# Two gated transformer layers on one core: nine of 24 weight splits on VectorE, group 0's attention batch by batch, a new written order

## The chip, the cores and the metric

One core of a Trainium2 chip. The number that counts is device microseconds of one launch. The engines are TensorE (PE, with its weight loads shown apart as PEld), VectorE (DVE), ScalarE (ACT), GpSimd (POOL) and SyncE (SP), which here only starts DMAs. Each engine runs its own instruction list in order; they meet at semaphores.

## The reference

The input x has 16 batches of 128 tokens and 256 channels, the context ctx the same shape. Four sublayers follow one another, each a residual with a tanh gate in front and a layernorm inside:

```
x = x + tanh(g_xattn[0]) * wkv(w, u, layernorm(x), ctx)            # a scan over the 128 tokens
x = x + tanh(g_ffn[0])   * sign_ffn(layernorm(x))                  # relu(h @ sign(up)) @ sign(down), 1024 hidden
x = x + tanh(g_xattn[1]) * attention(layernorm(x), [ctx, own k/v]) # 256 keys per query, one head of 256
x = x + tanh(g_ffn[1])   * moe(layernorm(x))                       # one shared and 7 routed experts, top 3
```

An expert is `(silu(x @ w1) * (x @ wg)) @ w2` with 256x256 weights; all eight are computed for every token and the three chosen ones weighted.

## The kernel before, in words

The 16 batches are worked in eight groups of two, group 0 to 7. Layernorms keep tokens on the partitions; a transpose through TensorE (an identity as second operand) turns them for the products. All products that need precision are done in three parts: an operand is split into a rounded part "hi" and a remainder "lo", and hi by hi, hi by lo and lo by hi are summed in PSUM. For the 24 expert weights (eight experts, three each) ScalarE makes the rounded part (`moe_hi`) and GpSimd the remainder by a subtraction (`moe_lo`, L830), all during the first 80 us.

One block of 12 matmuls in the last sublayer is one expert's first product (`h1`), second (`h2`) or third (`out`), 24 blocks a group. While TensorE works at a group's experts, the first three sublayers of the next group are put between the blocks, as side work. Groups 0 and 1 are different: group 0's first three sublayers have no expert work beside them, and a part of group 1's is put beside those.

The order is written out: the table `AT` gives every operation of every group a tick, and each engine walks the ticks and issues what is due on it. Within an engine nothing overtakes. A semaphore counts each step's end (`wait_ge`), so an operation that is placed early on its engine but whose inputs are late holds back all that stands behind it.

Names that matter, in the order of group 0: `ktr` transposes the first layernorm's output, `exp_a` and `exp_b` take exponentials, `q_scan` and `p_scan` are the two scans on VectorE, `eav`, `ebv`, `num` products and a sum on GpSimd, `den_inv` four reciprocals, `ytr` and `x1` end the first sublayer. `stat`, `mv`, `var`, `rstd`, `shift`, `norm` with a number 0 to 3 are a layernorm: statistics and mean/variance on VectorE, adding epsilon (L784), the power -0.5 (L788) and one product (L792) on GpSimd, the normalised rows on ScalarE (L638). `ltr` is the transpose behind it, L451. `up` (four pairs), `relu`, `hid_hi`, `hid_lo`, `dn` are the second sublayer, `qkv`, `score`, `max`, `expp`, `ptr` (transpose of the probabilities), `pt_copy`, `pv`, `att_copy`, `wo`, `x3` the third. Nearly all products share line L457, copies on ScalarE share L633.

PSUM has eight banks: `side` 0 to 2 for the side work, `h1_0`, `h1_1`, `h2_0`, `h2_1` for the experts' first two products, `expert_out`. Groups 0 and 1 use the expert banks too, as no expert needs them yet. Tile names in a profile leave the bank number out: "h" is any of the four.

## Time and profile before

| | |
|---|---|
| median of 3 runs | 503.63 us (503.46 to 505.12) |
| the profiled execution | 501.74 us, of which its span 500.0 us |
| TensorE busy | 451.9 us, 90% of the span |
| VectorE, ScalarE, GpSimd busy | 313.1, 238.9, 235.4 us |

The span runs from the first to the last instruction; 1.74 us of the profiled execution lie around it. Busy times are sums over the whole span, and say nothing of where an engine had to wait; the slices and windows by time do. In the first 80 us or so TensorE is partly idle, from then on it is busy in every slice, so the two stretches are read apart.

### The profile page before, as it was taken

What the parts mean: (1) busy time and instruction counts of PE and PEld (TensorE: products, weight loads), DVE (VectorE), ACT (ScalarE), POOL (GpSimd) and SP (SyncE); (2) the same over time, 40 slices, a digit from 0 to 9 for tenths busy, and PEclk for the clock granted to TensorE, in tenths of its full rate; (3) what the DMA queues carried; (4) which work ended last, traced back from release to release, by engine and by line L of the source; (5) the groups of instructions that cost most, each with busy time, mean ns of one, the idle gap of its engine ahead of it and who ended that gap; (6) DMA issues with size and microseconds to landing.
All of it is one profiled execution on the core that took longest, in us unless ns stands there. A gap on an engine that the chain in (4) does not pass through costs nothing.

```text
span 500.0 us, 9797 instructions
## 1 busy us (share of the span) xinstructions
PE 451.9 (90%) x3616; PEld 441.8 (88%) x3616; DVE 313.1 (63%) x696; ACT 238.9 (48%) x492; POOL 235.4 (47%) x270
## 2 busy tenths in 40 slices
PE   0054779999999999999999999999999999999996
PEld 0053658999999999999999999999999999999996
DVE  3839535974489528975488547854585647455654
ACT  2686446445545453355544555435553543432321
POOL 2698997534463255335353445415551433122332
PEclk9998799999999999999999999999999999999999
DMA  5993020030002000021002000010000000000000
GB/s 149 338 344 96 22 63 1 1 86 2 1 21 64 23 1 24 1 64 23 22 1 65 22 1 22 7 59 2 22 1 22 22 2 23 1 1 1 22 1 22
DMA packets 26783, 20.84 MB, mean 42 GB/s; under 512 B 2928, under 2 KB 26736, under 8 KB 26736
## 3 DMA queue, kind: packets, MB, share of 16 engines
q1 hardware_dynamic: 26736, 20.21, 13.5%
q8 instruction: 29, 0.48, 0.4%
q14 instruction: 18, 0.15, 0.1%
HBM read 18.11 MB, written 2.10 MB: 40 GB/s over the span
## 4 chain that ended last, share of the span: by engine, by line
PE 87%; POOL 4%; DVE 3%; issue 2%; ACT 1%; DMA 1%; SPq 1%; DVEq 0%; ACTq 0%; POOLq 0%
PE h L457 38%; PE side L457 25%; PE expert_out L457 20%; POOL moe_lo L830 3%; PE side L451 3%; DMA up_sign_raw<-in_upT_in 1%; PE side L481 1%; PE side L563 1%; DVE q_state L954 1%; POOL rstd L788 0%; ACT hid_lo_raw L709 0%; PE expert_out L593 0%; DVE down_row L919 0%; DVE x L1096 0%; POOL ea L839 0%
## 5 line engine op out<-in xcount | busy, mean ns | idle before, releaser
L855 POOL TENSOR_TENSOR gated_lo<-gated_lo_raw,gated_hi 128x512 fp32r<-128x512 f32 x64 | 83.1, 1298 | 140.0 <-ACT gated_hi L633 140.0
L1096 DVE SCALAR_TENSOR_TENSOR x<-expert_out,wgt,x 128x256 f32<-128x256 f32 x112 | 48.9, 479 | 71.5 <-PE expert_out L457 70.9
L457 PE MATMUL h<-xmh,moe_hi 128*128 128x256 f32 x512 | 85.9, 290 | 0.0
L457 PE MATMUL h<-xml,moe_hi 128*128 128x256 f32 x512 | 82.2, 283 | 0.0
L457 PE MATMUL h<-xmh,moe_lo 128*128 128x256 f32 x512 | 82.1, 283 | 0.0
L457 PEld LDWEIGHTS h<-xmh,moe_hi 128*128 128x128 f32 x512 | 70.4, 191 | 0.7
L457 PEld LDWEIGHTS h<-xml,moe_hi 128*128 128x128 f32 x512 | 70.6, 192 | 0.0
L773 ACT ACTIVATE gated_lo_raw<-h 128x512 f32<-128x512 f32 x64 | 38.3, 599 | 67.5 <-PE h L457 41.2
L457 PEld LDWEIGHTS h<-xmh,moe_lo 128*128 128x128 f32 x512 | 70.3, 191 | 0.0
L633 ACT ACTIVATE gated_hi<-gated_lo_raw 128x512 fp32r<-128x512 f32 x66 | 41.5, 629 | 45.6 <-DVE gated_lo_raw L1081 44.2
L1081 DVE TENSOR_TENSOR gated_lo_raw<-gated_lo_raw,h 128x512 f32<-128x512 f32 x64 | 43.6, 682 | 25.2 <-PE h L457 24.0
L1076 DVE SCALAR_TENSOR_TENSOR gated_lo_raw<-gated_lo_raw,h 128x512 f32<-128x512 f32 x64 | 43.5, 680 | 22.0 <-ACT gated_lo_raw L773 21.8
L852 POOL TENSOR_TENSOR hid_lo<-hid_lo_raw,hid_hi 128x512 fp32r<-128x512 f32 x28 | 36.2, 1292 | 35.4 <-ACT hid_hi L633 34.5
L457 PE MATMUL expert_out<-moe_hi,gated_hi 128*128 128x256 f32 x256 | 43.1, 291 | 1.1 <-DVE x L1096 1.1
L457 PE MATMUL expert_out<-moe_hi,gated_lo 128*128 128x256 f32 x256 | 41.1, 283 | 0.0
L457 PE MATMUL expert_out<-moe_lo,gated_hi 128*128 128x256 f32 x256 | 41.1, 283 | 0.0
L457 PEld LDWEIGHTS expert_out<-moe_hi,gated_hi 128*128 128x128 f32 x256 | 35.4, 190 | 1.5 <-ACT gated_hi L633 1.2
L457 PEld LDWEIGHTS expert_out<-moe_hi,gated_lo 128*128 128x128 f32 x256 | 35.3, 191 | 0.0
L457 PEld LDWEIGHTS expert_out<-moe_lo,gated_hi 128*128 128x128 f32 x256 | 35.2, 191 | 0.0
L830 POOL TENSOR_TENSOR moe_lo<-moe_lo_raw,moe_hi 128x512 fp32r<-128x512 f32 x24 | 32.0, 1359 | 0.0
L709 ACT ACTIVATE hid_lo_raw<-side,up_col 128x256 f32<-128x256 f32 x48 | 20.1, 470 | 21.9 <-PE side L457 21.9
L954 DVE RECIPROCAL q_state<-q_state 128x128 f32<-128x128 f32 x32 | 28.8, 924 | 0.0
(196 smaller groups left out, 815.3 us busy)
## 6 DMA issues: line engine op xcount, KB each, us to landing
moe_lo_raw<-in_W SPq DMA_DIRECT2D x14, 256.0 KB, 6.5
xw<-in_x SPq DMA_DIRECT2D x8, 256.0 KB, 2.9
vT<-in_ctxT_in SPq DMA_DIRECT2D x16, 128.0 KB, 2.5
keys<-in_ctxT_in SPq DMA_DIRECT2D x16, 128.0 KB, 2.4
values<-in_ctx_in SPq DMA_DIRECT2D x8, 256.0 KB, 2.7
out<-x SPq DMA_DIRECT2D x8, 256.0 KB, 2.1
moe_lo_raw<-in_Wg SPq DMA_DIRECT2D x7, 256.0 KB, 6.3
up_sign_raw<-in_upT_in SPq DMA_DIRECT2D x4, 256.0 KB, 5.3
```

What stands on the lines that cost most here:

```text
L451: last = nc.tensor.transpose(dst[:, (c * G + b) * P:(c * G + b + 1) * P], src[:, b, c * P:(c + 1) * P], ident[:])
L457: last = nc.tensor.matmul(dst, a, b, start=(part == 0 and i == 0), stop=(part == parts - 1 and i == len(steps) - 1), skip_group_check=True)
L633: nc.scalar.activation(dst, src, ACT.Copy, scale=scale).then_inc(s[done], 1)
L709: last = nc.scalar.activation(hidden(n)[2][:, k * N:(k + 1) * N], up_bank(f, p)[:, k * N:(k + 1) * N], ACT.Relu, scale=up_col[:, 2 * p + k ...
L773: nc.scalar.activation(act_buf[:, n % 2], bank_h1[n % 2][:], ACT.Tanh, scale=-0.5).then_inc(s["tanhed"], 1)
L830: nc.gpsimd.tensor_tensor(moe_lo[:, e, i], moe_raw[:, e, i], f32(moe_hi[:, e, i]), ALU.subtract).then_inc(s["moe_lo_done"], 1)
L852: nc.gpsimd.tensor_tensor(lo, raw, f32(hi), ALU.subtract).then_inc(s["hid_lo_done"], 1)
L855: nc.gpsimd.tensor_tensor(gated_lo[:, n % 2], act_buf[:, n % 2], f32(gated_hi[:, n % 2]), ALU.subtract).then_inc(s["glo_done"], 1)
L954: nc.vector.reciprocal(part, part).then_inc(s["den_inv"], 1)
L1076: nc.vector.scalar_tensor_tensor(act_buf[:, n % 2], act_buf[:, n % 2], 1.0, bank_h1[n % 2][:], ALU.add, ALU.mult).then_inc(s["act_done"], 1)
L1081: nc.vector.tensor_tensor(act_buf[:, n % 2], act_buf[:, n % 2], bank_h2[n % 2][:], ALU.mult).then_inc(s["gated_done"], 1)
L1096: last = nc.vector.scalar_tensor_tensor(x23[g % 2][:, b], bank_out[:, b * D:(b + 1) * D], wgt[:, b, e - 1:e], x23[g % 2][:, b], ALU.mult, ...
```

## The change

- **Nine splits.** Of the 24 remainders of the expert weights GpSimd keeps the first 15 (experts 0 to 4). The last nine (`moe_lo_b`) are subtracted on VectorE. What waits for a remainder on TensorE waits for the one or the other counter.
- **Epsilon.** The addition of epsilon in each layernorm goes from GpSimd (L784, which goes away) to VectorE, behind the variance, in 32 places. The tile `eps` goes.
- **Batch by batch.** In group 0's attention each of the seven steps is issued for batch 0 and for batch 1 apart, with ticks of their own (`score0`, `max0`, ...). Batch 1 has banks of its own: its scores and its weighted values in `h1_0`, its turned probabilities and its output product in `h1_1`. In the other groups the same functions work on both batches at once; the counters count batches there too, and the turned probabilities lie in the bank by batch, then by half.
- **Transposes.** A transpose of a layernorm's output starts with batch 0, as soon as that is normalised.
- **Four banks.** Group 0's four `up` pairs write four banks (`h1_0`, `h1_1`, `side2`, `side0`) in place of two by turns.
- **New order.** Every entry of `AT` is new. The order of SyncE's loads changes little: the four up weights are loaded ahead of the gates.

The core of the diff; of the table the first line of a few entries only.

```diff
@@ table AT, and piece count @@
+OWN_PIECES = 15
-    "moe_lo": (87, 111, 117, 121, 130, 136, 141, 147, 151, 156, 168, 194, 197, 200, 206, 214, 217, 223, 227, 238,
...
+    "moe_lo": (105, 111, 115, 143, 147, 151, 160, 165, 173, 178, 183, 187, 192, 200, 208),
...
+    "moe_lo_b": (213, 220, 234, 237, 241, 246, 252, 255, 267),
-    "up": (122, 126, 131, 133, 247, 251, 254, 259, 404, 413, 425, 442, 585, 592, 600, 615, 774, 781, 791, 808, 947,
...
+    "up": (116, 119, 122, 125, 247, 251, 259, 264, 411, 430, 435, 447, 596, 606, 615, 625, 780, 788, 800, 808, 946,
...
+    "score0": (186, 190),
+    "pv0": (206, 211),
+    "wo0": (216, 222),
@@ banks and buffers @@
         def up_bank(f, p):
-            return bank_h1[p % 2] if f <= second else side[2]
+            if f == 0:
+                return (bank_h1[0], bank_h1[1], side[2], side[0])[p]
+        def split_through(eng, n):
+            if n < OWN_PIECES:
+                wait(eng, "moe_lo_done", n + 1)
+            else:
+                wait(eng, "moe_lo_b_done", n - OWN_PIECES + 1)
+        def score_bank(f, b):
+            return bank_h1[0][:, 0:2 * T] if f == 0 and b == 1 else side[2][:, b * 2 * T:(b + 1) * 2 * T]
+        def turned_bank(f, b):
+            return bank_h1[1] if f == 0 and b == 1 else side[1]
+        def attended_bank(f, b):
+            return bank_h1[0] if f == 0 and b == 1 else side[0]
@@ TensorE @@
-            def transpose4(dst, src):
-                for c in range(C):
-                    for b in range(G):
+            def transpose4(dst, src, ready=None):
+                for b in range(G):
+                    if ready:
+                        pe.wait_ge(s[ready[0]], G * ready[1] + b + 1)
+                    for c in range(C):
+            def score(f, batches):
+                for b in batches:
+                    pe.wait_ge(s["qc"], f + 1)
+                    pe.wait_ge(s["kc"], f + 1)
+                    pe.wait_ge(s["ld_keys"], 16 * C * (f + 1))
+                    accumulate([(score_bank(f, b), query(f)[:, c, b * P:(b + 1) * P], keys[:, :, c, b]) for c in range(C)],
+                               0, 1).then_inc(s["score"], 1)
+            def turn_prob(f, batches):
+                for b in batches:
+                    pe.wait_ge(s["expp"], G * f + b + 1)
+                    if f == 0:
+                        pe.wait_ge(s["kc"], 1)
+                    if second <= f < NG - 1:
+                        pe.wait_ge(s["x1_ready"], f + 2)
+                    for part in range(2):
+                        last = nc.tensor.transpose(turned_bank(f, b)[:, (b * 2 + part) * P:(b * 2 + part + 1) * P], prob[:, b, part], ident[:])
+                    last.then_inc(s["ptr"], 1)
+            def weigh(f, batches):
+                for b in batches:
+                    pe.wait_ge(s["pt_copied"], G * f + b + 1)
+                    pe.wait_ge(s["vc"], f + 1)
+                    pe.wait_ge(s["ld_vals"], 16 * (f + 1))
+                    for c in range(C):
+                        last = accumulate([(attended_bank(f, b)[:, c * N + b * P:c * N + (b + 1) * P], values[:, part, b, c * P:(c + 1) * P],
+                                            prob_t(f)[:, part, b]) for part in range(2)], 0, 1)
+                    last.then_inc(s["pv_done"], 1)
+            def project(f, batches):
+                for b in batches:
+                    pe.wait_ge(s["att_copied"], G * f + b + 1)
+                    if f == 0:
+                        pe.wait_ge(s["wo_ready"], 1)
+                    accumulate([(turned_bank(f, b)[:, b * D:(b + 1) * D], att_t(f)[:, d, b * P:(b + 1) * P], wo[:, d]) for d in range(C)],
+                               0, 1).then_inc(s["wo_done"], 1)
-                    if f <= second:
-                        relu_through(pe, n - 2)
+                    if f == 0:
+                        if p >= 2:
+                            pe.wait_ge(s["x1l"], 1)
+                    elif f == second:
+                        relu_through(pe, n - 4 if p < 2 else n - 2)
+                        if p == 0:
+                            pe.wait_ge(s["att_copied"], G)
+                        if p == 1:
+                            pe.wait_ge(s["x3_ready"], G)
                     elif p > 0:
                         relu_through(pe, n - 1)
                     elif f > second:
-                        pe.wait_ge(s["moe_lo_done"], 3 * e + 1)
+                        split_through(pe, 3 * e + 0)
@@ ScalarE @@
-                act.wait_ge(s[f"scaling{i}"], 3 * g + 3)
+                act.wait_ge(s[f"scaling{i}"], 2 * g + 2)
                 for b in range(G):
-                    last = nc.scalar.activation(dst[:, b], src[:, b], ACT.Identity, scale=rstd[i][:, 3, b:b + 1],
-                                                bias=rstd[i][:, 2, b:b + 1])
-                last.then_inc(s[f"norm{i}"], 1)
+                    nc.scalar.activation(dst[:, b], src[:, b], ACT.Identity, scale=rstd[i][:, 3, b:b + 1],
+                                         bias=rstd[i][:, 2, b:b + 1]).then_inc(s[f"norm{i}"], 1)
+            def exponent(f, batches):
+                for b in batches:
+                    act.wait_ge(s["maxed"], G * f + b + 1)
+                    wait(act, "rowinv", f)
+                    nc.scalar.activation(prob[:, b].rearrange("p k t -> p (k t)"), score_bank(f, b), ACT.Exp,
+                                         bias=row_max[:, b:b + 1], accum_out=row_sum[:, b:b + 1]).then_inc(s["expp"], 1)
+            def prob_copy(f, batches):
+                act.wait_ge(s["v_done"], f + 1)
+                if len(batches) == G:
+                    act.wait_ge(s["ptr"], G * f + G)
+                    last = nc.scalar.activation(prob_t(f).rearrange("p k b t -> p b k t"),
+                                                side[1][:].rearrange("p (b k t) -> p b k t", b=G, k=2), ACT.Copy)
+                    last.then_inc(s["pt_copied"], G)
+                else:
+                    for b in batches:
+                        act.wait_ge(s["ptr"], G * f + b + 1)
+                        copy(prob_t(f)[:, :, b], turned_bank(f, b)[:, b * 2 * P:(b + 1) * 2 * P].rearrange("p (k t) -> p k t", k=2), "pt_copied")
+            def att_copy(f, batches):
+                if len(batches) == G:
+                    act.wait_ge(s["pv_done"], G * f + G)
+                    nc.scalar.activation(flat(att_t(f)), side[0][:], ACT.Copy).then_inc(s["att_copied"], G)
+                else:
+                    for b in batches:
+                        act.wait_ge(s["pv_done"], G * f + b + 1)
+                        copy(att_t(f)[:, :, b * P:(b + 1) * P], halves(attended_bank(f, b)[:])[:, :, b * P:(b + 1) * P], "att_copied")
@@ GpSimd @@
-            def add_eps(i, g):
-                pool.wait_ge(s[f"moments{i}"], 2 * g + 2)
-                wait(pool, f"norm{i}", g)
-                nc.gpsimd.tensor_tensor(rstd[i][:, 0], mv[i][:, :, 1], eps[:], ALU.add).then_inc(s[f"scaling{i}"], 1)
             def power(i, g):
-                pool.wait_ge(s[f"scaling{i}"], 3 * g + 1)
+                pool.wait_ge(s[f"moments{i}"], 3 * g + 3)
@@ VectorE @@
-                dve.wait_ge(s[f"moments{i}"], 2 * g + 1)
-                wait(dve, f"scaling{i}", 3 * g)
+                dve.wait_ge(s[f"moments{i}"], 3 * g + 1)
+                wait(dve, f"scaling{i}", 2 * g)
                 if g == 0:
                     dve.wait_ge(s["consts"], 1)
                 nc.vector.memset(scratch[:, i:i + 1], 0.0)
                 for b in range(G):
                     last = nc.vector.bn_aggr(mv[i][:, b, 0:2], stat[i][:, b])
                 last.then_inc(s[f"moments{i}"], 1)
+                dve.wait_ge(s[f"moments{i}"], 3 * g + 2)
+                nc.vector.tensor_scalar(rstd[i][:, 0], mv[i][:, :, 1], EPS, None, ALU.add).then_inc(s[f"moments{i}"], 1)
+            def row_maximum(f, batches):
+                wait(dve, "expp", G * f)
+                if len(batches) == G:
+                    dve.wait_ge(s["score"], G * f + G)
+                    nc.vector.tensor_reduce(row_max[:], side[2][:].rearrange("p (b k) -> p b k", b=G), AX_X, ALU.max,
+                                            negate=True).then_inc(s["maxed"], G)
+                else:
+                    for b in batches:
+                        dve.wait_ge(s["score"], G * f + b + 1)
+                        nc.vector.tensor_reduce(row_max[:, b:b + 1], score_bank(f, b), AX_X, ALU.max,
+                                                negate=True).then_inc(s["maxed"], 1)
+            def add_attended(f, batches):
+                for b in batches:
+                    dve.wait_ge(s["wo_done"], G * f + batches[-1] + 1)
+                    dve.wait_ge(s["rowinv"], f + 1)
+                    nc.vector.scalar_tensor_tensor(x23[f % 2][:, b], turned_bank(f, b)[:, b * D:(b + 1) * D], row_inv[:, b:b + 1],
+                                                   x23[f % 2][:, b], ALU.mult, ALU.add).then_inc(s["x3_ready"], 1)
+                for i in due("moe_lo_b", tick):
+                    n = OWN_PIECES + i
+                    e, k = divmod(n, 3)
+                    dve.wait_ge(s["moe_hi_done"], n + 1)
+                    lower(moe_lo[:, e, k], moe_raw[:, e, k], f32(moe_hi[:, e, k]), "moe_lo_b_done")
```

How the order of three places moved. GpSimd, between the ramp of group 1's first layernorm and group 0's third layernorm (`rstd_2`); `moe_lo` is a split, `rstd_w` group 2's first layernorm. Before:

```order
L835 TENSOR_TENSOR p_state<-p_state,ramp 128x512
L830 TENSOR_TENSOR moe_lo<-moe_lo_raw,moe_hi 128x512 x6
L839 TENSOR_TENSOR ea<-ea,vT 128x512
L784 TENSOR_TENSOR rstd_w<-mv_w,eps 128x2
L830 TENSOR_TENSOR moe_lo<-moe_lo_raw,moe_hi 128x512
L784 TENSOR_TENSOR rstd_2<-mv_2,eps 128x2
L788 TENSOR_TENSOR rstd_2<-rstd_2,minus_half 128x2
L792 TENSOR_TENSOR rstd_2<-mv_2,rstd_2 128x4
```
Now:

```order
L908 TENSOR_TENSOR p_state<-p_state,ramp 128x512
L903 TENSOR_TENSOR moe_lo<-moe_lo_raw,moe_hi 128x512 x3
L916 TENSOR_TENSOR eb<-eb,vT 128x512
L912 TENSOR_TENSOR ea<-ea,vT 128x512
L903 TENSOR_TENSOR moe_lo<-moe_lo_raw,moe_hi 128x512 x3
L864 TENSOR_TENSOR rstd_2<-rstd_2,minus_half 128x2
L868 TENSOR_TENSOR rstd_2<-mv_2,rstd_2 128x4
```
Between the ramp and `rstd_2` stand six splits where seven stood, in two threes with `eb` and `ea` of group 1 between them. The additions of epsilon are gone, and group 2's first layernorm begins elsewhere.

TensorE, from group 0's scores to its output product (`wo`); `ea` is `ytr` of group 1, `xn2` the probabilities. Before:

```order
L457 MATMUL side2<-keys,gated_hi_raw 128x256 x4
L481 MATMUL h2_1<-ident,ea 128x128 x4
L563 MATMUL side1<-ident,xn2 128x128 x4
L457 MATMUL side0<-gated_lo_raw,values 128x128 x8
L457 MATMUL side1<-wo,gated_lo_raw 128x256 x4
```
Now:

```order
L481 MATMUL side2<-keys,gated_hi_raw 128x256 x2
L481 MATMUL h1_0<-keys,gated_hi_raw 128x256 x2
L542 MATMUL h2_1<-ident,ea 128x128 x4
L507 MATMUL side1<-ident,xn2 128x128 x2
L507 MATMUL h1_1<-ident,xn2 128x128 x2
L481 MATMUL side0<-gated_lo_raw,values 128x128 x4
L481 MATMUL h1_0<-gated_lo_raw,values 128x128 x4
L481 MATMUL side1<-wo,gated_lo_raw 128x256 x2
L481 MATMUL h1_1<-wo,gated_lo_raw 128x256 x2
```
Each step is two rows, one for a batch, on different banks.

ScalarE, from group 0's fourth layernorm (`xn2<-x23_0`) to group 1's last `hid_hi`. Before:

```order
L638 ACTIVATE xn2<-x23_0,rstd_3 128x256 x2
L709 ACTIVATE hid_lo_raw<-h1_0,up_col 128x256 x2
L633 ACTIVATE xmh<-side0 128x512
L633 ACTIVATE hid_hi<-hid_lo_raw 128x512
L709 ACTIVATE hid_lo_raw<-h1_1,up_col 128x256 x2
L633 ACTIVATE hid_hi<-hid_lo_raw 128x512
L680 ACTIVATE ea<-side0,chan 128x256 x2
L633 ACTIVATE cmp<-expert_out 8x256
L689 ACTIVATE eb<-side0,chan 128x256 x2
```
Now:

```order
L694 ACTIVATE xn2<-x23_0,rstd_3 128x256 x2
L689 ACTIVATE moe_hi<-moe_lo_raw 128x512
L689 ACTIVATE xmh<-side0 128x512
L689 ACTIVATE moe_hi<-moe_lo_raw 128x512 x2
L792 ACTIVATE hid_lo_raw<-h1_0,up_col 128x256 x2
L792 ACTIVATE hid_lo_raw<-h1_1,up_col 128x256 x2
L689 ACTIVATE hid_hi<-hid_lo_raw 128x512 x2
L689 ACTIVATE moe_hi<-moe_lo_raw 128x512
L689 ACTIVATE cmp<-expert_out 8x256
L763 ACTIVATE ea<-side0,chan 128x256 x2
L772 ACTIVATE eb<-side0,chan 128x256 x2
L792 ACTIVATE hid_lo_raw<-h1_0,up_col 128x256 x2
```
Before, two of group 1's four `relu` stood ahead of the fourth layernorm; now all four stand behind it, and four splits (`moe_hi`) stand in this stretch (the fourth `relu` and the last two `hid_hi` follow the last row).

## Rows read from the trace of the kernel before

**Rows 1.** the page, part 1: busy time, share of span, instructions

```profile
PE 451.9 (90%) x3616; PEld 441.8 (88%) x3616; DVE 313.1 (63%) x696; ACT 238.9 (48%) x492; POOL 235.4 (47%) x270
```

**Rows 2.** windows: us, busy time (count) of PE, PEld, DVE, ACT, POOL; clock, DMA

```profile
45.00:52.00 7.00, 0.01 (x1) 0.01 (x1) 5.78 (x14) 3.01 (x7) 6.57 (x8) 0.64 0.00 1
...
84.00:494.00 410.00, 409.76 (x3351) 404.41 (x3350) 265.14 (x597) 189.36 (x391) 170.21 (x183) 1.00 0.07 19
```

**Rows 3.** waits of PE after 84 us: us in total, times, longest

```profile
PE expert_out L457 <- DVE x L1096: 1.1, 1, 1.1
```

**Rows 4.** chain of waits, 0 to 130 us: start, us, what

```profile
6.14 6.56 DMA up_sign_raw<-in_upT_in
...
34.63 8.88 POOL moe_lo L830 x6
...
49.04 1.50 POOL rstd L788
...
93.54 1.44 PE h L457 x12
```

**Rows 5.** timeline of TensorE: start, us, line, out<-in, count [idle before <-releaser]

```profile
32.10 1.20 PE L457 MATMUL h<-xh,up_sign 128*128 128x256 f32 x4 [0.78 <-ACT xh L633]
...
51.99 1.11 PE L451 MATMUL side<-ident,xn 128*128 128x128 f32 x4 [7.13 <-ACT xn L638]
...
59.73 1.89 PE L457 MATMUL side<-keys,gated_hi_raw 128*128 128x256 f32 x8
...
64.80 2.05 PE L457 MATMUL side<-gated_lo_raw,values 128*128 128x128 f32 x16 [0.69 <-ACT gated_lo_raw L633]
...
83.99 0.28 PE L593 MATMUL expert_out<-ident,cmp 8*128 8x8 f32 x2
```

**Rows 6.** timeline of ScalarE

```profile
19.86 1.67 ACT L633 ACTIVATE att_hi<-att_lo_raw 128x512 fp32r<-128x512 f32 x3 [0.83 <-DMA att_lo_raw<-in_wvT_in]
...
37.47 0.82 ACT L709 ACTIVATE gated_lo_raw<-h,up_col 128x256 f32<-128x256 f32 x2
...
41.55 5.30 ACT L633 ACTIVATE moe_hi<-moe_lo_raw 128x512 fp32r<-128x512 f32 x10
...
50.84 1.09 ACT L638 ACTIVATE xn<-x,rstd 128x256 f32<-128x256 f32 x2 [3.99 <-POOL rstd L792]
...
62.38 0.47 ACT L740 ACTIVATE xn<-side,row_max 128x256 f32<-128x256 f32 x1 [1.84 <-DVE row_max L1005]
...
75.75 1.10 ACT L638 ACTIVATE xn<-x,rstd 128x256 f32<-128x256 f32 x2 [0.22 <-POOL rstd L792]
```

**Rows 7.** timeline of GpSimd

```profile
21.62 4.16 POOL L826 TENSOR_TENSOR att_lo<-att_lo_raw,att_hi 128x512 fp32r<-128x512 f32 x3
...
73.46 0.69 POOL L788 TENSOR_TENSOR rstd<-rstd,minus_half 128x2 f32<-128x2 f32 x1
...
74.23 1.28 POOL L852 TENSOR_TENSOR hid_lo<-hid_lo_raw,hid_hi 128x512 fp32r<-128x512 f32 x1
```

**Rows 8.** timeline of VectorE

```profile
14.80 1.23 DVE L944 TENSOR_TENSOR_SCAN q_state<-decay,ea 128x512 f32<-128x512 f32 x1 [4.82 <-ACT ea L680]
...
36.76 2.66 DVE L877 TENSOR_TENSOR hid_lo<-hid_lo_raw,hid_hi 128x512 fp32r<-128x512 f32 x2
...
45.28 0.65 DVE L994 TENSOR_TENSOR x<-side,down_row 128x512 f32<-128x512 f32 x1
...
48.02 0.15 DVE L873 BATCH_NORM_AGGREGATE mv<-stat 128x2 f32<-128x6 f32 x1
...
53.77 0.69 DVE L877 TENSOR_TENSOR gated_lo<-side,gated_hi 128x512 fp32r<-128x512 f32 x1 [2.88 <-ACT gated_hi L633]
...
61.65 0.69 DVE L1005 TENSOR_REDUCE row_max<-side 128x2 f32<-128x512 f32 x1 [2.13 <-PE side L457]
...
69.57 0.88 DVE L1014 SCALAR_TENSOR_TENSOR x<-side,row_inv,x 128x256 f32<-128x256 f32 x2 [2.50 <-PE side L457]
```

**Rows 9.** the page, part 5: reciprocals; busy us, mean ns | idle before

```profile
L954 DVE RECIPROCAL q_state<-q_state 128x128 f32<-128x128 f32 x32 | 28.8, 924 | 0.0
```

370 lines of the change are left out of this document (176 added, 194 removed), and 104 rows, old and new, of the table AT.

## Prediction

> **What bounds the kernel now.** Three views, from the whole to the stretch. The page's first part has TensorE busy for 90% of the span [rows 1]. The windows split that: from 84 to 494 us TensorE is busy for 409.76 of 410 us, and 42.2 of its 451.9 busy us lie elsewhere, so of the first 84 us about half are idle [rows 1, 2]. The list of waits has one entry behind 84 us, 1.1 us ahead of the very last product [rows 3]. So behind 84 us the time is the work of TensorE itself, which the change leaves as it is: the same products, an expert's block of 12 in 1.44 us [rows 4]. What can be won lies in front, and is measured by where TensorE gets its last unhidden input: the end of group 1's last `dn`, at 83.99 us (the small transposes behind it) [rows 5]. From there on blocks follow without a gap.
>
> The chain of waits says what the first 84 us consist of: the up weights' load, six splits in a row on GpSimd, a power on GpSimd of 1.50 us, then TensorE [rows 4]. It is a relay of single steps between engines; any step that stands behind a split of GpSimd waits for it.
>
> **The change along this chain.** I follow it from point to point, old time first, all in the profiled execution.
>
> *First up product, 32.10 us [rows 5].* The up weights come ahead of the gates now. The load that ended the wait at 12.70 us (6.14 + 6.56 [rows 4]) is issued some 1.5 us sooner, so the first sublayer's exponentials and scans are sooner by at least that. That much is hidden: the attention weights' rounded parts still start at 19.86, when their load lands [rows 6], and GpSimd's three remainders (4.16 us [rows 7]) can't start before 20.4. Behind them: one short remainder (0.2, estimated from its size), two layernorms' power and product at 0.7 + 0.2 (the power is 0.69; between the end of the row behind it, 75.51, and the layernorm at 75.75 lie 0.24 for the product [rows 6, 7]) with handovers, to 26.9. ScalarE: group 1's normalisation 25.9 to 27.0 (1.09 [rows 6]), one split 0.53 (ten in 5.30 [rows 6]), group 0's to 28.6. TensorE: group 1's transpose stands ahead of group 0's now, and waits for the ramp (1.3) to 28.3; two transposes at 1.11 [rows 5], a copy of 0.6: **31.2**. Won: 0.9.
>
> *Second layernorm, 50.84 us [rows 6].* The third pair's relu begins 5.4 us behind the first up product (37.47 against 32.10 [rows 5, 6]). Four products took 1.20 at first [rows 5], 24 would be 7.2; so the two banks held nothing up, and four banks win nothing here. 36.6; relu 0.8, three copies 1.7: 39.1. The last remainder takes 0.69 if GpSimd is quiet, which it is: its next split waits for a rounded part that ScalarE makes behind these copies. 39.8; before, under six splits, two took 2.66 [rows 8]. Two reciprocals of 0.92 [rows 9] stand ahead of the scaling: 41.7. From there to the variance 2.9 (45.28 to 48.17 [rows 8]); the epsilon on VectorE 0.2 to 0.3 (nearest row the 0.15 of the variance [rows 8], and nothing less than none); power and product 0.9; handovers: **46.2**. Won so far: 4.6.
>
> *Scores, 59.73 us [rows 5].* 8.9 us behind the layernorm before. Transposing batch 0 while batch 1 is normalised takes off half of 1.11: **54.5**. Won: 5.2.
>
> *Third residual, 70.45 us (69.57 + 0.88 [rows 8]).* 10.7 us behind the scores' start. Batch 1's way now: both scores 1.89 [rows 5], maximum 0.4, exponential 0.66 (0.47 and the read of its sum) [rows 6], half a turn 0.33, copy 0.4, half of the values' 2.05 [rows 5], a weight split of 0.53 that stands ahead of the copy on ScalarE, copy 0.4, half of the output product 1.0, half of 0.88: 7.1, with ten handovers of 0.1 8.1. The half-size maximum and copy aren't in the trace: between half and all of 0.69 and 0.60 [rows 8], together −0.2 to +0.7. **62.7**. Won: 7.8.
>
> *Fourth layernorm, 75.75 us [rows 6].* 5.3 us behind the residual before, as power and product stood between a split and a remainder on GpSimd (73.46, then 1.28 [rows 7]). GpSimd has finished its 15 splits by about 60 now (the last seven behind the scan's sum at about 50, 1.3 to 1.4 each). Statistics of batch 1, variance, epsilon, power, product: 2.1. ScalarE's list (from 60.6: three splits 1.6, two normalisations 2.0, a copy 0.5) ends at the same time: **64.7**. Won: 11.0.
>
> *End of group 1's last `dn`, 83.99 us.* Here much is given back. Before, group 1's up products were done beside group 0's attention; now they all follow it, and ScalarE issues from the layernorm on without a pause: normalisation 1.0, four splits 2.1, two copies 0.9, four relus 3.0, four exponentials 1.4, four rounded parts 2.1, together 10.5, to 75.2. GpSimd is longer: the exponentials are there at 72.0, the scan takes 1.23 [rows 8], then two products for the scan and two remainders stand in a row at 1.28 [rows 7], 5.1, to 78.4; the last product 0.5: **78.9**. And TensorE has done one block more by then (two experts' first products, not one), 1.44. Won in all: 83.99 − 78.9 + 1.44 = **6.5 us**.
>
> Behind that point the additions of epsilon (some 28 times 0.2 on VectorE) lie beside VectorE's 145 idle us in the 410 [rows 2]; nothing is added on TensorE. Own time 501.74 − 6.5 = 495.2; against the median, which is 1.9 above the profiled execution: 503.63 − 6.5 = **497.1 us**.
>
> *The price of nine splits on VectorE.* A remainder there takes 0.69 when one input comes from PSUM; two with both inputs from SBUF took 1.33 each while GpSimd ran splits (36.76 and 53.77 [rows 8]). Four of the nine stand ahead of what group 1's up products and group 2's transpose need. I take 0.69, as GpSimd has but one ramp there; at 1.33 the sum is 2.6 less.
> The Trainium skill, GPSIMD Engine Reference, section "Specifications", says the two engines share SBUF interfaces, with contention for VectorE's instructions of two SBUF inputs. The trace agrees (1.33 against 0.69). By that rule a split moved to VectorE isn't won twice over, and all nine at 1.33 would cost 5.8 us more of VectorE's time.
>
> **Rivals.**
> - *The clock stays up.* In the pause of 7.13 us ahead of the second layernorm's transpose [rows 5] the granted clock fell from 2.4 to 1.2 GHz (mean 0.64 from 45 to 52 [rows 2]), and that transpose took 1.11. The pause is 6.4 us now (40.4 to 46.8). If the clock holds, 36 products at 0.12 (1.44 / 12 [rows 4]) take 4.3 in place of 5.9 (51.99 to 59.73 less the transpose and 0.75 for a copy and handovers) and the transpose half: 2.1 more, 495.0. For it: the shorter pause. Against: it is shorter by a tenth only. 0.12.
> - *The clock falls once more*, between the attention's end at 62.2 and the up products at 66.6, where TensorE has eight transposes only. Up pairs at half speed delay the first relu by 0.8 and the last by up to 3: 499.6. For it: the fall above. Against: ScalarE, not TensorE, is the bound there. 0.12.
> - *VectorE becomes the bound* behind the third residual: six splits at 1.33, four of them on the way of `xl` and `xml`, and group 2's scan behind them all: 3.9 less won, 501.0. 0.08.
> - *Slower.* Side work of the other groups is placed anew, and a wait on TensorE returns in every group. The place: `wo` has one block (1.44) behind the weighted values as cover. The copy it needs (0.6) can stand behind the next group's normalisation on ScalarE (1.09), and that behind a power that waits for a 1.28 remainder on GpSimd. If late by 1.6 us in six groups: 9.6 lost, 506.7. It decides from 6.5 / 6 = 1.1 us a group. For it: 1.69 is more than 1.44. Against: before, no group showed such a wait [rows 3], and the normalisation has the two blocks ahead for its cover too. 0.10.
>
> **How the numbers follow.** The forecast has 0.58; its own range is 495.0 to 499.5 (handovers, the half-size steps). 0.3% of the time, 1.5 us, is about what a measurement of this kernel can tell from no change. Faster: the forecast, both clock cases and half of the VectorE case, 0.84. Within 0.3%: the other half and the edge of the slower case, 0.06. Slower: 0.10. The range goes from 493.6 (the clock holds and the steps come out short) to 501.5 (VectorE at 1.33); about 0.15 is left out, most of it above.
>
> **What would show it.** TensorE's first up product near 31, scores near 54.5, third residual's end near 62.7, group 1's last `dn` near 79 with two expert blocks done; GpSimd's power behind the second layernorm's variance at 0.7 and not 1.5; batch 1's exponential read from bank `h`; behind 80 us still no wait of TensorE longer than that at the end. The forecast is wrong if TensorE shows waits in the windows behind 90 us, if the last `dn` ends later than 83, or if group 1's part takes longer than the 14 us reckoned from the fourth layernorm.

## The result, and the profile after

The changed kernel takes 496.68 us (median of 4, 496.61 to 497.14) against 503.69 (503.46 to 505.12): 7.0 us less, ratio 0.986 (95% interval 0.9819 to 0.9902). The forecast was 497.1. The number is right; its sum is not. About half of the 7 us comes from something that the sum held to be unchanged, and the term for the head, 6.5 us, was too large: the traces show 2.2. Executions of the kernel before differ among themselves: of the 45 beside the runs below, the ten with a mean granted clock of 0.990 took 501.0 to 502.5 us, the other 35, at 0.976 to 0.986, took 501.9 to 506.9; the changed kernel's ten took 495.5 to 497.1.

The page's first part, busy time of each engine and its share of the span of 494.2 us (profiled execution 496.61), against [rows 1]:

```profile
PE 451.0 (91%) x3616; PEld 439.6 (89%) x3616; DVE 331.1 (67%) x738; ACT 238.2 (48%) x494; POOL 222.2 (45%) x228
```

GpSimd has 13 us less, VectorE 18 more, as nine splits and 32 additions have moved. TensorE, the bound, has the same 3616 products in 0.9 us less.

The timeline of TensorE at the forecast's milestones (start and length in us, line, out<-in, count, idle before and what ended it), against [rows 5]:

```profile
30.65 1.20 PE L481 MATMUL h<-xh,up_sign 128*128 128x256 f32 x4 [0.78 <-ACT xh L689]
...
45.72 1.09 PE L475 MATMUL side<-ident,xn 128*128 128x128 f32 x4 [4.60 <-ACT xn L694]
...
54.21 1.02 PE L481 MATMUL side<-keys,gated_hi_raw 128*128 128x256 f32 x4
...
65.53 0.93 PE L475 MATMUL side<-ident,xn 128*128 128x128 f32 x4 [3.07 <-ACT xn L694]
66.22 1.02 PE L481 MATMUL h<-xh,up_sign 128*128 128x256 f32 x4
...
76.25 0.71 PE L481 MATMUL h<-xmh,moe_hi 128*128 128x256 f32 x4 [1.04 <-issue]
...
80.81 0.74 PE L481 MATMUL h<-down_sign,hid_lo 128*128 128x256 f32 x4 [1.00 <-POOL hid_lo L925]
...
82.05 0.73 PE L481 MATMUL h<-down_sign,hid_lo 128*128 128x256 f32 x4
82.62 0.64 PE L481 MATMUL h<-xmh,moe_hi 128*128 128x256 f32 x4
...
84.97 0.71 PE L481 MATMUL h<-xmh,moe_hi 128*128 128x256 f32 x4 [0.76 <-issue]
```

The second and fourth layernorm on ScalarE, the power on GpSimd and the third residual's second half on VectorE, against [rows 6, 4, 8]:

```profile
44.98 1.09 ACT L694 ACTIVATE xn<-x,rstd 128x256 f32<-128x256 f32 x2 [3.27 <-POOL rstd L868]
...
64.88 1.09 ACT L694 ACTIVATE xn<-x,rstd 128x256 f32<-128x256 f32 x2 [0.93 <-POOL rstd L868]
```

```profile
43.96 0.70 POOL L864 TENSOR_TENSOR rstd<-rstd,minus_half 128x2 f32<-128x2 f32 x1 [0.24 <-DVE rstd L951]
```

```profile
61.30 0.48 DVE L972 SCALAR_TENSOR_TENSOR x<-h,row_inv,x 128x256 f32<-128x256 f32 x1 [0.38 <-PE h L481]
```

The waits of TensorE behind 79 us (us in total, times, longest), against [rows 3]:

```profile
PE expert_out L481 <- DVE x L1192: 1.1, 1, 1.1
PE h L481 <- POOL hid_lo L925: 1.0, 1, 1.0
PE h L481 <- issue: 0.8, 1, 0.8
```

Up to the fourth layernorm the milestones come as forecast. Group 1's last `dn` ends at 82.6, not 78.9, behind a wait of 1.0 for a remainder, and ahead of the fourth block of the experts TensorE waits once more, 0.8. That fourth block is where the two kernels are best compared: from it on TensorE has no gap until the end. It starts at 84.97; before, the second began at 84.21, right behind the last row of [rows 5], and the fourth two blocks of 1.44 [rows 4] and a handover later, at 87.18. The head (all that lies ahead of this block) has won 2.2 us in these two executions.

The rest is in the stretch that was to stay as it is. The same window of both kernels, before first (us, busy time and count of PE, PEld, DVE, ACT, POOL; granted clock, DMA):

```profile
90.00:480.00 390.00, 390.00 (x3189) 384.87 (x3189) 252.75 (x571) 183.50 (x379) 163.12 (x174) 1.00 0.07 20
```

and after:

```profile
90.00:480.00 390.00, 389.99 (x3217) 384.04 (x3216) 259.96 (x587) 183.51 (x380) 160.87 (x151) 1.00 0.07 20
```

TensorE is full in both, at the same granted clock of 1.00, and yet gets 3217 products done where it did 3189: 0.9% more. From the fourth block's start to the last product's end it is 409.3 us before and 405.8 after, 3.5 us. No wait went away there; each product follows a little sooner.

### The profile page after: what moved, and what is told of

The parts are those of the page before. It is cut to its first block, busy times and chain, and to the rows that moved or that the text cites. A ratio compares the mean times of both kernels' runs of the same rounds, so it can differ in the third digit from the quotient of the medians.

```text
span 494.2 us, 9848 instructions
## 1 busy us (share of the span) xinstructions
PE 451.0 (91%) x3616; PEld 439.6 (89%) x3616; DVE 331.1 (67%) x738; ACT 238.2 (48%) x494; POOL 222.2 (45%) x228
## 4 chain that ended last, share of the span: by engine, by line
PE 88%; POOL 3%; SPq 2%; DVE 2%; issue 1%; DMA 1%; ACT 1%; DVEq 0%; ACTq 0%; POOLq 0%
PE h L481 39%; PE side L481 25%; PE expert_out L481 19%; PE side L475 3%; DMA att_lo_raw<-in_wvT_in 1%; POOL hid_lo L925 1%; POOL att_lo L899 1%; SPq L454 1%; PE side L507 1%; PE side L542 1%; POOL rstd_w L864 0%; SPq L451 0%; POOL rstd L864 0%; ACT xn L694 0%; DVE q_state L1049 0%
## 5 line engine op out<-in xcount | busy, mean ns | idle before, releaser
L928 POOL TENSOR_TENSOR gated_lo<-gated_lo_raw,gated_hi 128x512 fp32r<-128x512 f32 x64 | 86.3, 1348 | 128.7 <-ACT gated_hi L689 128.7
L481 PE MATMUL h<-xmh,moe_hi 128*128 128x256 f32 x512 | 84.8, 288 | 1.8 <-issue 1.8
L481 PEld LDWEIGHTS h<-xml,moe_hi 128*128 128x128 f32 x512 | 69.5, 189 | 0.0
L925 POOL TENSOR_TENSOR hid_lo<-hid_lo_raw,hid_hi 128x512 fp32r<-128x512 f32 x28 | 37.4, 1339 | 39.4 <-ACT hid_hi L689 38.7
L864 POOL TENSOR_TENSOR rstd<-rstd,minus_half 128x2 f32<-128x2 f32 x24 | 18.2, 760 | 58.7 <-DVE rstd L951 58.5
```

The lines of the kernel that those rows point to most:

```text
L481: last = nc.tensor.matmul(dst, a, b, start=(part == 0 and i == 0), stop=(part == parts - 1 and i == len(steps) - 1), skip_group_check=True)
L864: nc.gpsimd.tensor_tensor(rstd[i][:, 1], rstd[i][:, 0], minus_half[:], ALU.pow).then_inc(s[f"scaling{i}"], 1)
L925: nc.gpsimd.tensor_tensor(lo, raw, f32(hi), ALU.subtract).then_inc(s["hid_lo_done"], 1)
L928: nc.gpsimd.tensor_tensor(gated_lo[:, n % 2], act_buf[:, n % 2], f32(gated_hi[:, n % 2]), ALU.subtract).then_inc(s["glo_done"], 1)
```

## The experiments

Each was timed against the kernel before on the same chip: e1 to e4 on one, e5 to e8 on another, e9 to e12 on a third. e9 is the changed kernel once more. Where a run is set against the changed kernel and isn't e10 or e11, the two times are from different chips. "Fourth block" is the start of the experts' fourth block in the profiled execution; from there to the last product's end is "the rest".

| run | time, us | ratio to before (95%) | fourth block | the rest | products in 390 us |
|---|---|---|---|---|---|
| before | 503.3 to 504.2 | | 87.18 | 409.3 | 3189 |
| changed | 496.68 | 0.986 (0.9819 to 0.9902) | 84.97 | 405.8 | 3217 |
| e9_changed_again | 496.16 | 0.986 (0.9826 to 0.9895) | 84.21 | 405.9 | 3217 |
| e1_before_moved | 499.63 | 0.9907 (0.9875 to 0.9939) | 89.91 | 405.3 | 3221 |
| e2_after_unmoved | 500.38 | 0.9921 (0.9893 to 0.9949) | 85.27 | 409.6 | 3188 |
| e6_moe_odd_too | 499.59 | 0.9912 (0.9885 to 0.9939) | 84.46 | 409.2 | 3191 |
| e7_moe_odd | 496.83 | 0.985 (0.9821 to 0.988) | 86.48 | 405.8 | 3218 |
| e5_all_odd | 496.11 | 0.9842 (0.9814 to 0.987) | 84.78 | 405.4 | 3221 |
| e3_all_on_pool | 499.09 | 0.9898 (0.9869 to 0.9927) | 88.36 | 405.9 | 3217 |
| e4_joint_attention | 501.05 | 0.9933 (0.9908 to 0.9959) | 88.98 | 405.9 | 3217 |
| e8_remainders_first | 495.20 | 0.9816 (0.979 to 0.9843) | 81.32 | 406.7 | 3216 |
| e10_busy_pauses | 497.03 | 0.9873 (0.9842 to 0.9903) | 85.84 | 405.9 | 3216 |
| e11_all_three | 495.75 | 0.9848 (0.9816 to 0.9879) | 84.73 | 406.3 | 3214 |
| e12_before_nine | 504.73 | 1.0035 (1.0005 to 1.0064) | 92.15 | 409.3 | 3190 |

The head of one kernel varies by some us between executions: the fourth block starts at 87.18 before and at 89.91 in e1, which has the same order, and at 84.97 and 84.21 in two executions of the changed kernel. The rest doesn't: 405.8 and 405.9. So the head is judged by the times and by what waits for what, the rest by the traces.

### Where the operands begin (e1, e2, e5, e6, e7)

The change also touches the list of tiles in SBUF, where each tile begins at a multiple of 32 bytes behind the one ahead of it (places here are reckoned from the tiles' sizes; no trace prints them):

```diff
         half_gate = sb("half_gate", [P, 1])
+        minus_half = sb("minus_half", [P, G])
         down_row = sb("down_row", [P, D])
...
         earlier = sb("earlier", [P, NE, NE])
-        minus_half = sb("minus_half", [P, G])
-        eps = sb("eps", [P, G])
```

With `eps` gone all tiles from `xw0` on begin 32 bytes lower. Within 64 bytes, the expert weights begin at 0 in both kernels; `xmh`, `xml`, `gated_hi`, `gated_lo` began at 0 and now begin at 32; `xh`, `xl` and the hidden tiles began at 32 and now at 0. Theory A: that sets the pace. Theory B: the new order does. e1 gives the kernel before the new places, e2 gives the changed kernel the old ones (cut to the lines added):

```diff
# e1, on the kernel before: minus_half behind half_gate, and
         wgt = sb("wgt", [P, G, NE])
+        eps = sb("eps", [P, G])
# e2, on the changed kernel: minus_half behind earlier again, and
+        pad = sb("pad", [P, G])
```

> The kernel before in its old order, every instruction as it was; only tile starts change: eps stands behind the last tile and minus_half in front, so that xw0 and all behind it begin 32 bytes lower, as in the changed kernel (the operands xmh, xml, gated begin at an odd multiple of 32 bytes, xh, xl, hidden at a multiple of 64, which is the other way round from before). Theory A (where the operands begin sets the pace of the products): four expert products follow in 0.472 us in place of 0.480 as in the changed kernel, and the time is 3 to 4 us shorter, about 500.0. Theory B (the new order alone makes the time): no difference, 503.7 within 0.5.

> The changed kernel, every instruction as it is; an unused tile of the size of eps is put back and minus_half goes behind earlier, so that all tiles begin where they did before. Theory A (where the operands begin sets the pace): four expert products in 0.480 again and 3 to 4 us longer, about 500.2; what is left against before, some 3 us, is the won head. Theory B (the new order alone): 496.7 within 0.5.

The same window of e1:

```profile
90.00:480.00 390.00, 390.00 (x3221) 384.85 (x3220) 255.06 (x580) 184.45 (x380) 164.17 (x178) 1.00 0.07 20
```

and of e2:

```profile
90.00:480.00 390.00, 389.97 (x3188) 384.13 (x3187) 258.86 (x585) 182.24 (x378) 160.44 (x152) 1.00 0.07 20
```

The pace follows the places and not the order, both ways: 3221 products with the old order and the new places, 3188 with the new order and the old. In time, the places alone win 4.6 us (499.63 against 504.22; interval 3.1 to 6.3), and putting them back costs 3.7 to 4.2 (500.38 against 496.68 and 496.16). Theory B falls. What is left for order, banks, splits and epsilon together is e2 against before: 3.8 us (2.6 to 5.4). The three executions of e2 at a mean clock of 0.990 took 499.7 to 500.2, about 1.5 us less than the ten of before at that clock; the rest of the 3.8 lies in before's executions at a lower clock.

Which rule is it? Either the operand that is not a weight must begin at 32 (theory S), or the two operands of a product must not begin alike (theory R). e6 moves the expert weights to 32 as well, e7 moves only them, so that `xmh` is back at 0:

```diff
+        pad0 = sb("pad0", [P, 8])                      # e6, e7: ahead of moe_hi
         moe_hi = sb("moe_hi", [P, NE, 3, C, D], F32R)
...
+        pad1 = sb("pad1", [P, 8])                      # e6 alone: ahead of xmh
         xmh = sb("xmh", [P, C, N], F32R)
```

> The changed kernel with an unused tile ahead of moe_hi and one ahead of xmh: the expert weights and xmh, xml, gated all begin at an odd multiple of 32 bytes, xh and hidden too. Theory R (slow where both operands lie alike within 64 bytes): four expert products in 0.480 again, about 4 us longer than the changed kernel less 1 for the side products, 499.7. Theory S (slow where the operand that is not a weight begins at a multiple of 64): 0.472, 495.7.

> The changed kernel with one unused tile ahead of moe_hi: the expert weights begin at an odd multiple of 32 bytes, xmh, xml, gated at a multiple of 64, xh and hidden at an odd multiple. Theory R (slow where both lie alike): experts 0.472, up products 0.470, 495.7. Theory S (the operand that is not a weight decides): experts 0.480, 499.7.

The window of e6, both at 32:

```profile
90.00:480.00 390.00, 389.97 (x3191) 384.13 (x3191) 258.62 (x584) 182.42 (x379) 160.31 (x150) 1.00 0.07 20
```

and of e7, weights at 32 and the others at 0:

```profile
90.00:480.00 390.00, 390.00 (x3218) 384.04 (x3217) 260.40 (x589) 183.43 (x380) 162.23 (x153) 1.00 0.07 20
```

Theory R holds for the expert products in all four cases: 0 and 0, 32 and 32 are slow, 0 and 32, 32 and 0 are fast. It doesn't matter here which of the two is the operand that is loaded ahead of the product: in the `h` products the weights are, in the `out` products `gated` is, and the one rule fits both.

e5 asks whether the side products follow the same rule (pads ahead of `xh` and of `xmh`, so that both kinds begin at 32 and all weights at 0):

> The changed kernel with two unused tiles of 32 bytes a row, ahead of xh and ahead of xmh: xh, xl, hidden, keys, values and xmh, xml, gated all begin at an odd multiple of 32 bytes, the weights at multiples of 64 as they do. Theory A (a pair of operands of which both begin at a multiple of 64 is slow): the up, down and q/k/v products go from 0.477 back to 0.470 us per four, the experts stay at 0.472; some 170 fours of them behind the head, about 1 us shorter, 495.7. Theory C (only the experts' operands matter, the side products' two paces were chance): no difference, 496.7.

It is 3221 products against 3217 and 496.11 against 496.16 us: 0.1% in the trace, nothing in the times. For the side products the rule doesn't hold as it stands. The four `side<-att_hi,xh` products take 0.468 to 0.470 us to the start of the next four where both operands begin at 0 (changed, e9, e1), and 0.475 to 0.479 where `xh` begins at 32 (before, e2, e5, e6, e7), means of 6 or 7 between 100 and 470 us: the reverse. So "alike within 64 bytes" is what the four cases of the expert products share, and not shown to be the whole rule.

### The parts of the change (e3, e4, e12)

e3 puts all 24 splits back on GpSimd in the new order (`OWN_PIECES = 24`, and the nine ticks appended to `moe_lo`).

> The changed kernel with all 24 remainders on GpSimd, the nine at the ticks they have on VectorE. Theory A (GpSimd's time in the first 80 us is what the split of the work saves): nine times 1.3 us more on GpSimd, of which its pauses of 2.5 us ahead of the fourth layernorm's power and of 5.3 us ahead of group 1's remainders hide a part; the fourth layernorm is 2 to 3 us later, the end of group 1's last dn 4 us later, the time about 500.5. Rival (VectorE pays for the nine what GpSimd saves, since the two slow one another): within 0.7 of 496.7.

499.09, 2.4 to 2.9 us more than the changed kernel; the intervals overlap, but the fourth block is 3.4 us later, and TensorE waits 2.3 us for group 1's second layernorm and twice for GpSimd's remainders:

```profile
PE expert_out L475 <- ACT ea L694: 2.3, 1, 2.3
PE h L481 <- POOL hid_lo L925: 2.0, 2, 1.4
```

Theory A, at some two thirds of its size.

e12 does the reverse: the nine splits alone, in the old order.

```diff
-    "moe_lo": (87, 111, ..., 206, 214, 217, 223, 227, 238, 243, 248, 252, 266),
+    "moe_lo": (87, 111, ..., 206),
+    "moe_lo_b": (214, 217, 223, 227, 238, 243, 248, 252, 266),
```

> The kernel before with one part of the change alone: the last nine remainders of the expert weights go to VectorE, each at the tick it had on GpSimd; order, attention, banks, epsilon and the places of all tiles stay. Theory A (the nine splits pay only together with the new order): GpSimd is free ahead of the fourth layernorm, but the product behind its power stands behind a remainder that waits for ScalarE at 74.15, so the normalisation stays at 75.5 and the time within 0.6 of 503.9. Rival (the splits are the gain): the fourth layernorm 2.5 us sooner, and 501.4.

504.73 against 503.3: nothing won. The 1.4 us more are not shown to be a loss by the splits either: five of the twelve executions had a mean clock of 0.975 or 0.976 and took 506.8 to 507.5, the six at 0.986 and 0.990 took 501.8 to 504.4, where before's took 501.0 to 504.4. GpSimd's timeline behind the third residual shows why nothing is won (the profiled execution is one of the five; its third residual ends at 74.1, 3.6 later than before's):

```profile
76.20 0.54 POOL L791 TENSOR_TENSOR rstd<-mv,eps 128x2 f32<-128x2 f32 x1 [6.41 <-DVE mv L880]
76.82 1.02 POOL L795 TENSOR_TENSOR rstd<-rstd,minus_half 128x2 f32<-128x2 f32 x1
78.47 1.28 POOL L859 TENSOR_TENSOR hid_lo<-hid_lo_raw,hid_hi 128x512 fp32r<-128x512 f32 x1 [0.63 <-ACT hid_hi L640]
79.71 0.20 POOL L799 TENSOR_TENSOR rstd<-mv,rstd 128x4 f32<-128x4 f32 x1
```

GpSimd is idle for 6.4 us ahead of the power, and still the layernorm's product, 1.9 us behind the power's end, waits for a remainder that the old order puts ahead of it. Freed time on an engine is worth something only if what is late next doesn't stand behind something else: the splits and the order pay together. The order without the splits is e3 against before, 5.1 us, less the 3.5 to 4.6 of the places: 0.5 to 1.6, against 3.8 for both. The four banks, the moved epsilon and the transposes by batch were not tested apart.

e4 takes group 0's attention on both batches at once, in the shared banks (one tick per step, that of the second batch).

> The changed kernel with group 0's attention on both batches at once in the shared banks, each step at the tick its second batch has now. Theory A (the way from the scores to the third residual is on the path to the end): from the scores to the residual 10.2 in place of 7.6 us, and the time 2.5 us longer, 499.2. Rival (behind the fourth layernorm GpSimd's remainders set the end, so that a part of the delay is swallowed there): at most 1 us longer.

501.05: 4.4 to 4.9 us more, beyond both. TensorE's window in the attention (granted clock in the third column from the end), and the values' products:

```profile
54.00:62.00 8.00, 5.99 (x30) 4.91 (x28) 3.96 (x11) 3.27 (x9) 6.12 (x8) 0.79 0.25 72
```

```profile
58.20 3.60 PE L472 MATMUL side<-gated_lo_raw,values 128*128 128x128 f32 x16 [0.77 <-ACT gated_lo_raw L691]
```

From the scores to the third residual's end it is 12.3 us (53.20 to 65.46), against 7.6 in the changed kernel: 2.6 of the 4.7 more are the serial steps that were expected. Most of the rest is the clock, which fell to 1.2 GHz for a part of this window while TensorE waited between them: the 16 products of the values took 3.60 us, where two times eight take 2.1. The two of the twelve executions at a mean clock of 0.990 took 498.3 and 499.1, which is theory A's size; the two at 0.976 and 0.979 took 503.1 and 503.2. The batch-by-batch steps win twice: they overlap, and they leave TensorE no pause above 0.42 us between the scores and the output product.

### The end of the head (e8, e10, e11)

e8 tests the term that was too large. Five entries of the table change (cut to their first ticks), so that GpSimd does `ea`, then the remainders, then the other group's layernorm and `eb`, and VectorE does `ffn` ahead of `r_biased`:

```diff
-    "rstd0": (11, 89, 214, 273,   "shift0": (14, 92, 223, 276,   "ebv": (44, 132, 284,
+    "rstd0": (11, 89, 214, 296,   "shift0": (14, 92, 223, 297,   "ebv": (44, 132, 298,
-    "ffn": (148, 306,   "act": (296, 302,
+    "ffn": (148, 298,   "act": (296, 297,
```

> The changed kernel with seven instructions put elsewhere: on GpSimd group 1's last two hid_lo go directly behind the product ea, ahead of the power and product of another group and of the product eb; on VectorE group 1's ffn (and the product of expert 1) goes ahead of r_biased. Theory A (the step of the forecast that was mis-sized, the end of group 1's last dn, is late by what stands ahead of these remainders on GpSimd): the remainder's 1.0 us wait and the 0.76 us wait ahead of the experts' second products go, the fourth block of experts starts at 82.5 in place of 85.0, and the time is 2 to 2.5 us shorter, 494.4. Rival (the scan's numerator, now later on GpSimd, or VectorE's router steps turn up as a new wait of TensorE between 85 and 110 us): within 0.7 of 496.7.

TensorE in e8:

```profile
74.79 0.71 PE L481 MATMUL h<-xmh,moe_hi 128*128 128x256 f32 x4 [1.04 <-issue]
...
79.31 0.75 PE L481 MATMUL h<-down_sign,hid_lo 128*128 128x256 f32 x4
...
81.32 0.63 PE L481 MATMUL h<-xmh,moe_hi 128*128 128x256 f32 x4
...
88.94 0.84 PE L475 MATMUL side<-ident,xn 128*128 128x128 f32 x4 [0.19 <-ACT xn L694]
```

The waits of 1.00 and 0.76 are gone. From the first to the fourth block it takes 6.5 us in place of 8.7: 2.2 won, of 2.5 expected. 0.8 comes back later (the rest is 406.7 in place of 405.9, part of it the short wait at 88.94), in part as the rival had it. The time is 495.20, 1.0 to 1.5 less than the changed kernel's and between the two expectations. The six executions (493.9 to 495.3) all lie below the changed kernel's ten (495.5 to 497.1), on other chips, and the intervals against before overlap; so the trace shows the gain in the head, and the times leave its net size open. It is the fastest kernel of the study.

e10 fills two pauses of TensorE with products that nobody reads, to see what the fallen clock costs (this product 36 times in the first pause, 24 times in the second):

```diff
+                    nc.tensor.matmul(dst[:, 0:D], up_sign[:, 0, 0:P], down_sign[:, 0], start=True, stop=True, skip_group_check=True)
```

> The changed kernel with 60 more products on TensorE whose results nobody reads: 36 behind group 0's last dn (the pause of 4.6 us ahead of the second layernorm's transpose), 24 behind group 1's transpose of the second layernorm's input (the pause of 3.1 us ahead of the fourth's). Theory A (TensorE idles in these pauses, the granted clock falls behind them, and the products behind each run at half pace): the granted clock in 47 to 54 us goes from 0.59 to 1 and in 62 to 70 us from 0.79 to 1, the 36 q/k/v products take 4.5 in place of 7.7 us, group 1's first up products 0.47 a four in place of 0.86; 2 to 3.5 us shorter, 494. Rival (VectorE and GpSimd, not TensorE, set the pace there): the clock holds and the time gains less than 0.7.

TensorE's timeline in e10:

```profile
41.13 4.47 PE L530 MATMUL expert_out<-down_sign,up_sign 128*128 128x256 f32 x36
...
47.48 0.72 PE L481 MATMUL side<-gated_hi,att_hi 128*128 128x256 f32 x4 [0.73 <-issue]
...
51.79 1.03 PE L481 MATMUL side<-keys,gated_hi_raw 128*128 128x256 f32 x4
...
62.66 1.10 PE L475 MATMUL expert_out<-ident,ea 128*128 128x128 f32 x4 [3.81 <-ACT ea L702]
63.41 4.55 PE L530 MATMUL side<-down_sign,up_sign 128*128 128x256 f32 x24
```

GpSimd and ScalarE:

```profile
49.73 10.10 POOL L911 TENSOR_TENSOR moe_lo<-moe_lo_raw,moe_hi 128x512 fp32r<-128x512 f32 x7
```

```profile
64.98 1.08 ACT L702 ACTIVATE xn<-x,rstd 128x256 f32<-128x256 f32 x2
```

The first filling does what it should: the clock holds (1.00 from 47 to 54 us, 0.59 in the changed kernel), the scores start at 51.79 in place of 54.21. And it is worth nothing: 497.03 us. The won 2.4 us turn into a wait of 3.81 for group 1's second layernorm, whose power stands on GpSimd behind seven splits in a row until 59.8. At the fourth layernorm e10 is no sooner than the changed kernel: 64.98 and 64.88. For this pause the rival was right. For the second the run decides nothing: in the new pause the clock falls, to 0.66 from 62 to 66 us, and the second filling begins at half pace and ends at 67.8. It is in the way itself, since the normalised rows that TensorE should transpose next were there at 66.1. e11 has e8's order, these fillings and e5's places:

> The changed kernel with all three edits that the runs speak for: the remainders first (as in the run of that name), the pauses filled, and the operands at odd multiples of 32 bytes. Theory A (the three gains are in different places and add up): 1.5 to 2.5 for the remainders, 2 to 3.5 for the pauses, 0.5 for the places, together 491.5. Rival (the remainders were late only because the up products ran at half pace, so the first two are one gain): 493.5.

495.75, short of both expectations, and no better than e8 alone. In the profiled executions the fourth block starts at 84.73, 3.4 us later than in e8: the wait for group 1's second layernorm is there again (3.84), and so is a second filling that ends behind the fourth layernorm.

## Why the prediction was right, and where it was wrong

**Right: the milestones to 65 us.** First up product 30.65 (31.2 forecast), second layernorm 44.98 (46.2), scores 54.21 (54.5), third residual's end 61.78 (62.7), fourth layernorm 64.88 (64.7). GpSimd's power behind the second layernorm's variance took 0.70, as forecast, in place of 1.50 [rows 4]. The nine splits on VectorE took 0.71 on average, so the price taken for them was the right one. Two steps in between were longer than forecast, and shorter ones made up for it. From the second layernorm to the scores it took 9.2 us, not 8.3: TensorE's pause was 4.60 and not 6.4, but the granted clock fell all the same (0.59 from 47 to 54 us), and six of the nine fours behind it ran at half pace, where it was four of nine before. And the fourth layernorm came 3.1 us behind the third residual, not 2.0: beside three of the splits on VectorE GpSimd's power took 1.06 and its product 0.63, in place of 0.69 and 0.20. The rival on the slower side didn't come: behind 85 us TensorE waits only at the end, 1.1 us as before [rows 3].

**Wrong: "behind 84 us the time is the work of TensorE itself, which the change leaves as it is".** The same products, but not the same pace: 3.5 us in the traces, 3.7 to 4.6 by e1 and e2. The sum had nothing for it. That `eps` goes was in the change; what its 32 bytes do to the places of all the tiles behind it wasn't asked, and so the term stood at nothing without a reason.

**Wrong: the end of group 1's last `dn`, 78.9 us; it was 82.6.** The mechanism was the forecast one, remainders in a row on GpSimd, but the row is longer and slower. In the changed kernel, ScalarE's second `relu` and exponentials for the scan:

```profile
69.83 0.84 ACT L792 ACTIVATE hid_lo_raw<-h,up_col 128x256 f32<-128x256 f32 x2 [0.87 <-PE h L481]
...
72.39 0.81 ACT L763 ACTIVATE ea<-side,chan 128x256 f32<-128x256 f32 x2
```

VectorE:

```profile
73.23 2.11 DVE L1039 TENSOR_TENSOR_SCAN q_state<-decay,ea 128x512 f32<-128x512 f32 x1
...
81.07 2.19 DVE L1132 SCALAR_TENSOR_TENSOR biased<-expo,red,router_bias 128x8 f32<-128x8 f32 x2
...
84.19 0.68 DVE L1094 TENSOR_TENSOR x<-h,down_row 128x512 f32<-128x512 f32 x1
```

GpSimd:

```profile
74.22 1.61 POOL L864 TENSOR_TENSOR rstd_w<-rstd_w,minus_half 128x2 f32<-128x2 f32 x1
75.91 0.21 POOL L868 TENSOR_TENSOR rstd_w<-mv_w,rstd_w 128x4 f32<-128x4 f32 x1
76.08 1.29 POOL L912 TENSOR_TENSOR ea<-ea,vT 128x512 f32<-128x512 f32 x1
77.33 1.29 POOL L916 TENSOR_TENSOR eb<-eb,vT 128x512 f32<-128x512 f32 x1
78.58 3.42 POOL L925 TENSOR_TENSOR hid_lo<-hid_lo_raw,hid_hi 128x512 fp32r<-128x512 f32 x2
81.96 1.28 POOL L920 TENSOR_TENSOR p_state<-p_state,eb 128x512 f32<-128x512 f32 x1
```

The exponentials for the scan are there at 73.2, not 72.0: 1.2, of which 0.87 is ScalarE's wait for an up pair that ran at half pace. The scan takes 2.11 in place of 1.23: 0.9. A power and a product of another group's layernorm, which the sum left out, hold the product `ea` back by 0.7. The two remainders take 3.42 in place of 2.56: 0.9. Together 3.7, the whole miss; e8 took the other group's power and `eb` out of this row, and the wait went. And `ffn`, which the experts' second products wait for, stands behind two small operations that VectorE couldn't finish until GpSimd was through (2.19 us): the 0.76 at 84.97. So the head won 2.2 in the traces and 3.8 by e2, where the sum had 6.5. One of the prediction's own signs of being wrong came: group 1's part took 17.7 us from the fourth layernorm (64.88 to 82.6), not 14.

**That the number came out is luck.** Against the sum, the head won 4.3 less in the traces and the pace 3.5 more. Two smaller terms weren't in it. The profiled execution of before is 1.9 us quicker than its median, that of the changed kernel 0.1; the forecast took its 6.5 off the median as if both kept the same distance: 1.9 more. And outside the span the changed kernel's profiled execution spends 2.4 us in place of 1.7: 0.7 less. Together that is 0.4 more than the sum, where 0.5 was measured. Without the places the forecast's mechanism would have given 500.4 (e2), inside the whole range (to 501.5), outside the forecast's own (495.0 to 499.5) and 3 above the forecast.

Why before's median is slower than its profiled execution, e1's trace shows in one way. It has the old order at a mean clock of 0.986, and VectorE's two remainders `hid_lo` take 6.50 us in place of 2.66 [rows 8], beside GpSimd's six splits, which take 7.47 in place of 8.88 [rows 4]:

```profile
36.50 6.50 DVE L877 TENSOR_TENSOR hid_lo<-hid_lo_raw,hid_hi 128x512 fp32r<-128x512 f32 x2
```

```profile
34.38 7.47 POOL L830 TENSOR_TENSOR moe_lo<-moe_lo_raw,moe_hi 128x512 fp32r<-128x512 f32 x6
```

Its second layernorm is 2.8 later for that, at 53.64. In the changed kernel no split runs beside them (a row of three ends at 31.5), and the two took 1.41 and 0.68. Whether before's other executions lost their time in the same place is not shown.

Two slips in the prediction change nothing: 451.9 less 409.76 is 42.1 us, not 42.2, and the cases that it counts as faster add up to 0.86, not 0.84.

**The rivals.** "The clock falls once more" came true in part, and cost the 0.87 us of ScalarE above: the granted clock is 0.79 from 62 to 70 us,

```profile
62.00:70.00 8.00, 4.85 (x25) 4.38 (x26) 6.66 (x19) 6.20 (x13) 2.91 (x3) 0.79 0.00 0
```

and group 1's first 16 up products took 0.84 a four until 69.6. "The clock stays up" didn't come, and had a wrong price: e10 shows that the 2.1 us it was to win are lost again to GpSimd's seven splits. "VectorE becomes the bound" named the right contention at the wrong place: not at the splits but at the scans and remainders, and at GpSimd's power beside the splits.

## What to carry to other kernels

A change that adds, drops or moves a tile moves all tiles behind it: before crediting an order with the gain, compare the products' count in a stretch where TensorE is full in both kernels. Where the sum follows a relay, list every instruction that stands ahead on the engine in the new order, those of other groups too, and take durations from rows where the other engines are as busy as they will be. Freed engine time and a new order can pay only together: test both halves alone. And before a gain from one profiled execution is taken off a median, look whether the executions of that kernel are alike.
